# Small dependent GpSimd writes behind the dispatch scatters of a routed-expert kernel

### Which function is being tuned?

```python
x = x + _L0_xcond_ref(cond_1024, ctx_1024, _layernorm(x), ...)   # 3 rounds of attention, MLP, layernorm
x = x + _L0_ffn_ref(_layernorm(x), ...)
...
tki = jax.lax.top_k(masked, 8)[1]                 # 8 of 32 experts for each token
combine = (one_hot(tki, 32) * tkw[..., None]).sum(1)
g = silu(einsum('th,eih->tei', h, w_gate))
u = einsum('th,eih->tei', h, w_up)
routed = einsum('tei,ehi->th', g * u * combine[:, :, None], w_down)
shared = silu(h @ sh_gate.T) * (h @ sh_up.T) @ sh_down.T
return routed + shared
```

### What does the change do?

Behind each of the 128 dispatch scatters GpSimd writes zeros to a small buffer of its own, 128 x 24 float32, that nothing reads, and waits on its own semaphore until the write is complete. Behind each of the first 88 scatters (all of blocks 0 and 1, and 24 of the 32 of block 2) it does so twice, behind the other 40 once: 216 writes.

```diff
+        idle = sb("idle", [P, 24])
...
             def dispatch(i, step):
...
                 for k in (2 * (step % 4), 2 * (step % 4) + 1):
                     gp.indirect_dma_start(
                         out=xrows[:, :], out_offset=bass.IndirectOffsetOnAxis(ap=place_of[:, g, k:k + 1], axis=0),
                         in_=tokrow[:, g, :], in_offset=None).then_inc(dispatched[i], 16)
+
+                    for _ in range(2 if i * TQ * TOPK + 2 * step < 88 else 1):
+                        gp.memset(idle[:, :], 0.0).then_inc(pool_seq, 1)
+                        gp.wait_ge(pool_seq, seq.add())
```

### Where does the old version spend its time?

The page is one execution under the profiler, slowest core; times in us unless marked ns, Lnnn a source line. Parts: engine busy times, 40 slices in busy tenths (PEclk is TensorE's granted clock), DMA queues, the critical chain, the costliest instruction groups (busy, mean ns, idle before and its releaser), DMA issues.

```text
span 651.0 us, 11422 instructions
## 1 busy us (share of the span) xinstructions
PE 567.8 (87%) x2621; PEld 420.2 (65%) x2621; DVE 412.6 (63%) x1616; ACT 358.4 (55%) x945; POOL 377.2 (58%) x420
## 2 busy tenths in 40 slices
PE   3999989979999689869979999977999959999950
PEld 2665546654766446637658888855888848878740
DVE  7856935795759887875854444422544437878726
ACT  3748758766686748324205666633566635656530
POOL 4314303461254278887777777777777776755640
PEclk9989979997999799987999999988999989999995
DMA  8993000000000023463379997736666669999727
GB/s 280 398 396 135 0 1 2 0 1 0 2 0 2 0 91 112 171 254 121 132 261 311 314 332 253 223 122 227 200 211 201 195 220 323 353 326 318 261 101 295
DMA packets 58238, 116.28 MB, mean 179 GB/s; under 512 B 8747, under 2 KB 41567, under 8 KB 56127
## 3 DMA queue, kind: packets, MB, share of 16 engines
q1 hardware_dynamic: 43823, 72.65, 33.4%
q0 software_dynamic: 13776, 41.83, 17.1%
q10 hardware_dynamic: 576, 1.08, 0.5%
HBM read 61.29 MB, written 54.23 MB: 177 GB/s over the span
## 4 chain that ended last, share of the span: by engine, by line
PE 63%; POOL 9%; DVE 9%; DMA 7%; ACT 6%; issue 5%; SPq 0%; DVEq 0%; POOLq 0%; ACTq 0%
PE ps L1923 19%; PE ps L1940 9%; PE ps L1564 6%; POOL xrows L562 5%; PE ps L1579 5%; PE ps L1913 5%; PE ps L1603 3%; PE ps L1590 3%; PE ps L1933 2%; POOL yrows L655 2%; PE ps L1550 2%; DVE tokrow L700 2%; DMA arena<-yrows 2%; ACT hat L1314 2%; PE ps L1699 2%
## 5 line engine op out<-in xcount | busy, mean ns | idle before, releaser
L1923 PE MATMUL ps<-arena,mats 128*128 x636 | 168.7, 389 | 9.0 <-ACT mats L1365 8.8
L562 POOL DMA_INDIRECT xrows<-tokrow,place_of x128 | 129.3, 1010 | 44.4 <-issue 36.9
L1923 PEld LDWEIGHTS ps<-arena,mats 128*128 128x128 f32 x636 | 111.1, 195 | 19.6 <-issue 10.5
L1225 DVE TENSOR_TENSOR mats<-ps,mats 128x128 f32<-128x128 f32 x159 | 46.3, 291 | 118.9 <-ACT mats L1372 106.2
L655 POOL DMA_INDIRECT yrows<-hatT,mats x89 | 87.2, 980 | 35.6 <-ACT hatT L1380 16.7
L1940 PE MATMUL ps<-arena,mats 128*128 x318 | 97.5, 389 | 1.0 <-DVE mats L1232 1.0
L1372 ACT ACTIVATE mats<-ps 128x128 f32<-128x128 f32 x159 | 44.2, 278 | 61.6 <-PE ps L1923 60.9
L498 POOL TENSOR_SCALAR var_eps<-variance 128x4 f32<-128x4 f32 x24 | 5.3, 219 | 105.6 <-ACT hat L1306 105.4
L1365 ACT COPY mats<-ps 128x256 f32<-128x256 f32 x159 | 57.9, 365 | 13.6 <-PE ps L1913 13.4
L1380 ACT ACTIVATE hatT<-ps,mats 128x256 f32<-128x256 f32 x89 | 42.2, 474 | 36.2 <-PE ps L1940 35.9
L1940 PEld LDWEIGHTS ps<-arena,mats 128*128 128x128 f32 x318 | 48.9, 194 | 14.3 <-issue 2.5
(11 more groups left out here) (214 smaller groups left out, 1041.6 us busy)
## 6 DMA issues: line engine op xcount, KB each, us to landing
hat<-xrows SPq DMA_DIRECT2D x81, 160.0 KB, 3.7
rows<-xrows SPq DMA_DIRECT2D x78, 160.0 KB
arena<-in_experts SPq DMA_DIRECT2D x4, 1920.0 KB, 16.7
hat<-yrows SPq DMA_DIRECT2D x6, 1024.0 KB, 5.8
tokrow<-yrows SPq DMA_DIRECT2D x6, 1024.0 KB
xrows<-padrow SPq DMA_DIRECT2D x32, 160.0 KB
xrows<-padrow SPq DMA_DIRECT2D x1, 4960.0 KB, 29.3
arena<-in_experts SPq DMA_DIRECT2D x2, 2304.0 KB, 16.7
```

What stands on the lines that cost most here:

```text
L562: gp.indirect_dma_start(out=xrows[:, :], out_offset=bass.IndirectOffsetOnAxis(ap=place_of[:, g, k:k + 1], axis=0), in_=tokrow[:, g, :], in ...
L1923: mm = te.matmul(bank(6 + u)[:, 0:2 * I], turned_row[u][:, dc * P:(dc + 1) * P], arena[:, dc * D:(E - 1) * WCOL + (dc + 1) * D][:, bass.ds ...
```

### What were the times without the change?

| what | value |
|---|---|
| time of the profiled execution | 652.61 us |
| its span | 651.0 us |
| TensorE busy | 567.8 us (87%) |
| GpSimd (POOL) busy | 377.2 us (58%), 420 instructions |
| VectorE busy | 412.6 us (63%) |
| ScalarE busy | 358.4 us (55%) |
| dispatch scatters, L562 | 128, 129.3 us busy, 1010 ns each, 228.8 to 441.4 us |
| result scatters, L655 | 159 in three groups of 89, 40 and 30, means 980 to 1048 ns |
| DMA | 116.28 MB, mean 179 GB/s |

### What happened to the run time?

The kernel now needs 4.6% more time.

The changed kernel took 677.77 us (median of 10 runs, 674.13 to 684.45), the kernel before 647.57 us (median of 10, 645.7 to 657.34). The ratio is 1.0459, with a 95% interval of 1.0424 to 1.0493: 30.2 us slower. The ratio is that of the means without the slowest run of each kernel, which was disturbed (684.45 and 657.34 us).

The account below looks back on a forecast made before the run. GpSimd's serial queue of indirect transfers was taken to bound the kernel up to the result scatter at 526 us. 88 x 0.34 + 40 x 0.13 = 35 us, plus 1 or 2 for VectorE: 649.2 + 36 = 685 us, range 673 to 700.

Parts of the forecast that it names:

- the mechanism: GpSimd from 228.8 to about 540 us: a never-waiting serial queue; additions ahead of the 526 us result scatter move the end almost one for one.
- the price of a step: GpSimd between dispatch scatters: two writes add 0.28 to 0.40 us over 1.27, one write 0.08 to 0.19.
- the way to the other side: Writes disappear in 0.30 us of issue, first 64 dispatches have slack before 338 us: 653 us; chance of within 1% 0.04.
- up to 0.12 more for the wait behind the last write: GpSimd, behind a place's last write: a possible addition to the 1.54 us step with two writes.
- the scatter at the end of the step: The next dispatch scatter on GpSimd, behind the writes: claimed to take 1.04 us instead of 0.96.
- Competition of VectorE: VectorE competing with GpSimd's small writes: may add 1 or 2 us to the whole.
- the 0.30 us of issue: GpSimd's gap ahead of each dispatch scatter before the change; claimed not to be paid on top of the gaps around the writes.

### Why was the prediction right, and where a term was too large?

Forecast were 685 us with a range of 673 to 700; measured were 677.8 us against 647.6. The side and the mechanism were right, the price of a step (from the start of one scatter to the start of the next) was some 20% too high. The rest of the distance is small: the forecast started from 649.2 us, the median of three runs, and the median of ten was 647.6.

**The mechanism: right.** The prediction said that GpSimd is a saturated serial queue from the first dispatch scatter until about 540 us, and that what is added to it ahead of the result scatter at 526 us moves the end almost one for one. That is the main cause of the measured outcome. In the profiles the time from the first dispatch to that scatter, the 95th result scatter, grew from 297.3 to 327.4 us, by 30.1 us, and the kernel took 30.2 us more. With the writes behind the first 64 dispatch scatters alone the kernel was 18.2 us slower, with those behind the other 64 alone 11.9, in sum 30.1. So the slack of the first 64 dispatches ahead of the tile loop, on which the way to the other side built, saved nothing that the runs show. And 54 writes with waits put where GpSimd otherwise waits for results cost nothing (649.0 us against 648.1), though they gave it 14 us more to do.

**The size of a step: too large.** The prediction put the step with two writes at 1.54 us "and up to 0.12 more for the wait behind the last write", and took 0.34 us over the old 1.27 as its middle, with 0.13 for one write (its lower end for two writes, 0.28, is 0.27 by its own sum). Measured were 1.55 us and 1.37 to 1.38, so 0.285 and 0.11. The term that was mis-sized is the scatter at the end of the step. The prediction took it from a row of the kernel before, where a scatter behind two normalisation operations has a gap of 0.17 us and takes 1.04. Behind a write it takes 0.96 with a wait and 0.97 without one, so the 1.04 belongs to those operations and was 0.08 too long. The two writes with the wait between them take 0.31 us, just as forecast, and the gap behind the last wait is 0.28, so the wait's price of 0.11 lies at the upper end of the "up to 0.12", of which the middle took half. That is 88 x 0.34 + 40 x 0.13 = 35 us forecast and 88 x 0.285 + 40 x 0.11 = 29.5 us by the rows measured.

**Competition of VectorE: not seen.** One or two us were added for it. A write took 132 ns in the median, somewhat over the 115 ns estimated, and 207 at most, and the steps account for 29.5 of the 30.2 us without such a term. No run changed VectorE's load.

**What the price is made of: left unseparated by the prediction, shown by the runs.** The strongest way to the other side was that the writes disappear in the 0.30 us of issue, and that only some 4 us reach the end. The writes by themselves do just that: with all 216 writes in place and only their waits deferred the kernel took 651.9 us, 4.4 us more than before. With one wait behind each pair it was 668.2 us, with a wait behind each write 677.8. So of the 30 us about 4 are the writes, about 16 the 128 waits behind the last write of a place, and about 10 the 88 waits between two writes. The runs show these prices, not what in the queue makes them.

The Trainium skill, "GPSIMD Engine Reference", section 2.1 (Instruction dispatch), says that the completion of a Pool instruction gates only what waits on its semaphore and does not hold back the next Pool instruction. The trace agrees: two writes back to back take 0.18 to 0.19 us together, less than twice the 0.13 of one alone; with a wait between them they take 0.31.

The Trainium skill, "Perfetto Trace Analysis", section "DMA Instruction — SWDGE (GPSIMD)", says that the profiled end of such an instruction is the end of the making of descriptors and not of the movement of data. The trace agrees: a dispatch scatter is 0.96 us long and its data land 2.5 us behind its issue in the median, while the next one starts after 1.27 us.

### What carries over to other kernels?

A serial queue that is full over a long stretch sets the time by its sum: look for the stretch in which the engine never waits for data, count its instructions, and price a change by the step from start to start, not by busy time. The same small writes cost nothing where the queue had slack, 0 to 0.05 us a place where they fitted into the gap between two scatters, and 0.11 (one write) to 0.285 us (two) where the engine had to wait for each of them in a full queue. So waits of an engine for its own small writes are best deferred until the result is needed, and the slack in front of a stage is no comfort if the same queue is behind later on.

### What did the runs show of the hardware that was not expected?

- A wait of GpSimd for its own last write costs 0.12 to 0.13 us each, whether a write (0.31 us for a pair instead of 0.18) or a scatter (0.28 us of gap instead of 0.16) stands behind it.
- A 128x24 write between two scatters without such a wait costs nothing (1.27 us a step with and without it), a second one 0.05 us.
- Behind two or three writes, each waited for, the gap ahead of a late result scatter, which has two waits of its own, was 0.62 us, and ahead of the first dispatch scatter of blocks 1 and 2, with three waits of its own, 0.70 us. Ahead of a dispatch scatter without such waits it was 0.28 us, and behind a pair with a single wait it was 0.28 in either case. Behind a single write it was 0.28, too, but for two gaps of 0.89 us in the changed kernel. Why is open.
